# Moving the masked key copies of a retention layer from VectorE to ScalarE, with a shorter routing

**Profiler page.** One profiled execution on the slowest core, in us unless ns is written; L12 is line 12 of the kernel. 1 busy time (PEld: TensorE's weight loads), 2 busy tenths in 40 slices (PEclk: granted clock), 3 DMA queues, 4 the chain that ended last, 5 costly groups with the idle time before them and its releaser, 6 DMA issues.

```text
span 435.4 us, 12458 instructions
## 1 busy us (share of the span) xinstructions
PE 253.9 (58%) x4062; PEld 229.5 (53%) x4063; DVE 300.7 (69%) x774; ACT 210.9 (48%) x397; POOL 268.4 (62%) x253
## 2 busy tenths in 40 slices
PE   0687768876967675121468778787887876320000
PEld 0576657665856565010358778686886866320000
DVE  5687897888788974265046787787778778502982
ACT  1354362635343433271055876786787678212420
POOL 3342428586838684575002588888888888871692
PEclk9998896698588796555598999999999999585555
DMA  7235466473528621025766365675576461005642
GB/s 255 70 102 177 106 184 179 119 216 115 172 81 248 178 72 34 32 90 103 242 192 206 114 207 162 214 256 158 177 249 197 144 230 34 28 13 166 199 143 72
DMA packets 69721, 64.61 MB, mean 148 GB/s; under 512 B 7785, under 2 KB 53136, under 8 KB 69680
## 3 DMA queue, kind: packets, MB, share of 16 engines
q1 hardware_dynamic: 63920, 55.00, 41.7%
q0 software_dynamic: 4608, 8.54, 6.0%
q10 hardware_dynamic: 1152, 0.54, 0.6%
HBM read 31.30 MB, written 12.81 MB: 101 GB/s over the span
## 4 chain that ended last, share of the span: by engine, by line
PE 25%; issue 24%; DVE 19%; POOL 13%; ACT 7%; DMA 7%; DVEq 1%; SPq 1%; POOLq 1%; ACTq 0%
PE ps L557 12%; PE ps L566 5%; POOL routed_rows L1090 4%; DMA ca<-expert_outputs 3%; DVE hb L1001 3%; DVE ca L995 3%; PE ps L456 2%; POOL rstd L1070 2%; DVE ca L969 2%; ACT ca L681 2%; ACT turned L675 2%; POOL k L1078 1%; POOL k L1079 1%; PE ps L487 1%; DMA routed_rows<-rowb,slots 1%
## 5 line engine op out<-in xcount | busy, mean ns | idle before, releaser
L1119 POOL DMA_INDIRECT expert_outputs<-ob,oid x80 | 105.3, 1316 | 33.2 <-issue 20.2
L557 PE MATMUL ps<-xtT,wst 128*128 128x128 f32 x640 | 79.0, 284 | 19.4 <-DVE ca L969 15.7
L557 PEld LDWEIGHTS ps<-xtT,wst 128*128 128x128 f32 x640 | 76.3, 199 | 22.2 <-DVE xtT L963 12.6
L1090 POOL DMA_INDIRECT routed_rows<-rowb,slots x56 | 55.4, 990 | 38.3 <-issue 27.6
L600 ACT COPY turned<-ps 32x128 f32<-32x128 f32 x128 | 32.9, 257 | 66.4 <-PE ps L437 65.2
L566 PE MATMUL ps<-wdn,hb 128*128 x320 | 42.1, 288 | 24.0 <-DVE hb L1001 24.0
L456 PE MATMUL ps<-turned 128*128 128x128 f32 x256 | 49.9, 356 | 10.3 <-issue 7.9
L566 PEld LDWEIGHTS ps<-wdn,hb 128*128 128x128 f32 x320 | 39.3, 200 | 26.3 <-issue 26.2
L456 PEld LDWEIGHTS ps<-turned 128*128 128x128 f32 x256 | 43.3, 256 | 13.5 <-issue 9.8
L963 DVE COPY xtT<-ps 128x512 f32<-128x512 f32 x20 | 13.7, 684 | 32.5 <-PE ps L542 32.5
L1126 POOL TENSOR_SCALAR turn<-ca 128x1024 f32<-128x1024 f32 x20 | 21.5, 1103 | 18.9 <-DVE ca L989 18.9
(11 more groups left out here) (126 smaller groups left out, 595.8 us busy)
## 6 DMA issues: line engine op xcount, KB each, us to landing
wst<-wmf SPq DMA_DIRECT2D x80, 256.0 KB, 2.4
turned<-in_v_blocks SPq DMA_DIRECT2D x32, 256.0 KB, 2.8
xt<-routed_rows SPq DMA_DIRECT2D x80, 66.0 KB
xa<-in_x SPq DMA_DIRECT2D x8, 256.0 KB, 3.6
masked<-in_ctx SPq DMA_DIRECT2D x16, 128.0 KB, 3.7
cs<-in_ctx SPq DMA_DIRECT2D x32, 64.0 KB, 2.5
masked<-expert_outputs SPq DMA_DIRECT2D x8, 256.0 KB, 3.4
ca<-expert_outputs SPq DMA_DIRECT2D x8, 256.0 KB, 4.0
```

What stands on the lines that cost most here:

```text
L557: mm = pe.matmul(ps[:, 2 * q + k, (2 * i + c) * P:(2 * i + c + 1) * P], wst[p][:, w:w + P], xtT[h][:, (2 * q + i) * P:(2 * q + i + 1) * P] ...
L1090: pool.indirect_dma_start(xg, bass.IndirectOffsetOnAxis(ap=slots[is_last(R)][:, c:c + 1], axis=0), rowbs[is_last(R)][:, c * ROW:(c + 1) * ...
L1119: pool.indirect_dma_start(yg, bass.IndirectOffsetOnAxis(ap=oid[par][:, t:t + 1], axis=0), ob[:, t * P:(t + 1) * P], None, bounds_check=K * ...
```

**Starting point.**

- median of 3 runs: 437.84 us
- the profiled execution's own time: 437.23 us
- its span in the trace: 435.4 us
- VectorE (DVE) busy: 300.7 us (69%)
- GpSimd (POOL) busy: 268.4 us (62%)
- TensorE matmuls (PE) busy: 253.9 us (58%)
- ScalarE (ACT) busy: 210.9 us (48%)

**Task.**

```python
def retention_forward(Q, K, V):
    q = _xpos(split(Q, HEAD), downscale=False)
    k = _xpos(split(K, HEAD), downscale=True)
    v = split(V, HEAD)
    scores = jnp.einsum('bhsd,bhtd->bhst', q, k) * D[None]   # D: causal, with decay
    out = jnp.einsum('bhst,bhtd->bhsd', scores, v)
...
# the expert layer
scores = jnp.einsum('btd,nd->btn', x, router_w) + router_bias
topv, topi = jax.lax.top_k(scores, TOPK)
weights = jax.nn.softmax(topv, axis=-1)
mag = jnp.einsum('td,ndh->tnh', fx, bank_mag)
freq = jnp.einsum('td,ndh->tnh', fx, bank_freq)
hidden = jnp.tanh(mag) * jnp.cos(jax.nn.softplus(freq) + 0.1 + bank_phase[None, :, :])
out_all = jnp.einsum('tnh,nhd->tnd', hidden, bank_down)
... # the two chosen rows, weighted, then an RMS norm
x = x + _L0_xattn_ref(_layernorm(x, axis=-1), ctx_1024, ctx_1024)
x = x + _L0_ffn_ref(_layernorm(x, axis=-1), ...)
```

**Change tried.** ScalarE writes the four masked key copies, one instruction per copy, with the mask as a scale per partition; VectorE no longer does. In the routing the one-hot compare reads the integer indices directly, the reduction writes integer slots directly, the running count is kept in bfloat16 alone, and GpSimd writes the row numbers into the row buffer.

```diff
 (ScalarE)
+            def take_k(m, i):
+                act.wait_ge(s["k_turned"], m + 1)
+                wait(act, s["scores_done"], m - 1)
+                spread = kT[i % 2].rearrange("p (c j t) -> p j c t", c=CHUNKS, j=JH)
+                for j in range(JH):
+                    ins = act.activation(spread[:, j], PK.rearrange("p (c t) -> p c t", c=CHUNKS), ACT.Copy,
+                                         scale=cst[:, C_HEAD + HEAD * j:C_HEAD + HEAD * j + 1])
+                ins.then_inc(s["k_copied"], 1)
...
                     if more:
                         take_q(n + 1, (i + 1) % 4)
+                        take_k(n + 1, (i + 1) % 4)
 (VectorE)
-            def take_k(m, i):
-                dve.wait_ge(s["k_turned"], m + 1)
-                wait(dve, s["scores_done"], m - 1)
-                dve.tensor_tensor(kT[i % 2].rearrange("p (c j t) -> p c j t", c=CHUNKS, j=JH),
-                                  PK.rearrange("p (c t) -> p c t", c=CHUNKS).unsqueeze(2).to_broadcast([P, CHUNKS, JH, CHUNK]),
-                                  cst[:, C_HEAD:C_HEAD + 32:HEAD].unsqueeze(1).unsqueeze(3).to_broadcast([P, CHUNKS, JH, CHUNK]),
-                                  ALU.mult).then_inc(s["k_copied"], 1)
...
-                dve.tensor_copy(ixf[:, :].rearrange("p (b k) -> p b k", k=K), mi3[:, :, 0:K]).then_inc(s["ixf_done"], 1)
...
-                dve.wait_ge(s["ixf_done"], R + 1)
                 dve.tensor_tensor(oh4, iota.to_broadcast([P, GRP, K, E]),
-                                  ixf[:, :].rearrange("p (b k) -> p b k", k=K).unsqueeze(3).to_broadcast([P, GRP, K, E]),
+                                  mi3[:, :, 0:K].unsqueeze(3).to_broadcast([P, GRP, K, E]),
                                   ALU.is_equal).then_inc(s["oh_done"], 1)
...
-                dve.tensor_tensor(macc[:, :], macc[:, :], msum[:, :], ALU.add).then_inc(s["macc_done"], 1)
+                dve.wait_ge(s["macc_copied"], R + 1)
+                wait(dve, s["pos_done"], R + 1)
+                dve.tensor_tensor(macc[:, :], macc[:, :], msum[:, :], ALU.add).then_inc(s["macc_copied"], 1)
                 dve.wait_ge(s["prod_done"], R + 1)
-                dve.tensor_reduce(slf[:, :], prod[:, :].rearrange("p (c e) -> p c e", e=E), AX.X,
-                                  ALU.add).then_inc(s["slf_done"], 1)
...
-                dve.tensor_copy(macc_b[:, :], macc[:, :]).then_inc(s["macc_copied"], 1)
...
-                dve.tensor_copy(slots[is_last(R)][:, :], slf[:, :]).then_inc(s["slot_done"], 1)
-                dve.tensor_copy(rowb[:, :].rearrange("p (c w) -> p c w", w=ROW)[:, :, P].bitcast(I32),
-                                batch(rowid, R, GRP * K)).then_inc(s["row_id"], 1)
+                    dve.tensor_reduce(slots[is_last(R)][:, :], prod[:, :].rearrange("p (c e) -> p c e", e=E), AX.X,
+                                      ALU.add).then_inc(s["slot_done"], 1)
 (GpSimd, at the head of each group's scatter)
+                    if not is_last(R):
+                        wait(pool, s["rows_scattered"], 16 * GRP * K * R)
+                    pool.tensor_copy(rowbs[is_last(R)][:, :].rearrange("p (c w) -> p c w", w=ROW)[:, :, P].bitcast(I32),
+                                     batch(rowid, R, GRP * K)).then_inc(s["row_id"], 1)
```

More of the change, by code:

```diff
@@ L168, in build @@
         mx8, mi8 = sb("mx8", GRP * 8), sb("mi8", GRP * 8, U32)
-        ixf = sb("ixf", GRP * K)
         oh = sb("oh", GRP * K * E)
         msel = sb("msel", GRP * E, BF16)
-        posb, prod, slf = sb("posb", GRP * E), sb("prod", GRP * K * E), sb("slf", GRP * K)
+        posb, prod = sb("posb", GRP * E), sb("prod", GRP * K * E)
         slots = [sb(n, GRP * K, I32) for n in ("slots", "last_slots")]
-        msum, macc = sb("msum", E), sb("macc", E)
-        macc_b = sb("macc_b", E, BF16)
+        msum, macc = sb("msum", E), sb("macc", E, BF16)
         v12 = sb("v12", B * K)
@@ L220, in build @@
             xln_done xln_turned xln_copied logits_done
-            lg_done max_done maxi_done ixf_done oh_done sel_done pos_done posb_done prod_done slf_done slot_done
-            row_copied row_id msum_done macc_done macc_copied rows_scattered v12_done
+            lg_done max_done maxi_done oh_done sel_done pos_done posb_done prod_done slot_done
+            row_copied row_id msum_done macc_copied rows_scattered v12_done
             cnt_done tab tab_ready scores_apart ratio_done eps_done fills_done pad_ready
@@ L499, in positions @@
                 pe.matmul(P_POS.rearrange("p (b e) -> p b e", e=E), ones_b[:, :],
-                          macc_b[:, :].unsqueeze(1).to_broadcast([P, GRP, E]), start=False, stop=True).then_inc(s["pos_done"], 1)
+                          macc[:, :].unsqueeze(1).to_broadcast([P, GRP, E]), start=False, stop=True).then_inc(s["pos_done"], 1)
             pe.wait_ge(s["rw_copied"], 1)
@@ L523, in _ @@
             pe.wait_ge(s["macc_copied"], NG + 1)
-            pe.matmul(P_CNT, ones_b[:, :], macc_b[:, :], start=True, stop=True).then_inc(s["cnt_done"], 1)
+            pe.matmul(P_CNT, ones_b[:, :], macc[:, :], start=True, stop=True).then_inc(s["cnt_done"], 1)
             pe.wait_ge(s["chosen_done"], 1)
@@ L630, in _ @@
             act.wait_ge(s["zero_ready"], ZEROED)
+            act.wait_ge(s["consts_in"], 16)
             for i in range(GRP):
@@ L633, in _ @@
             take_q(0, 0)
+            take_k(0, 0)
             def body(G):
@@ L727, in _ @@
                 dve.memset(t[:, :], 0.0).then_inc(s["zero_ready"], 1)
-            dve.memset(macc[:, :], 0.0).then_inc(s["macc_done"], 1)
-            dve.memset(macc_b[:, :], 0.0).then_inc(s["macc_copied"], 1)
+            dve.memset(macc[:, :], 0.0).then_inc(s["macc_copied"], 1)
             dve.memset(zero16[:, :], 0.0).then_inc(s["zero_ready"], 1)
@@ L861, in place @@
                 dve.wait_ge(s["msum_done"], R + 1)
-                dve.wait_ge(s["macc_done"], R + 1)
-                dve.tensor_tensor(macc[:, :], macc[:, :], msum[:, :], ALU.add).then_inc(s["macc_done"], 1)
+                dve.wait_ge(s["macc_copied"], R + 1)
+                wait(dve, s["pos_done"], R + 1)
+                dve.tensor_tensor(macc[:, :], macc[:, :], msum[:, :], ALU.add).then_inc(s["macc_copied"], 1)
                 dve.wait_ge(s["prod_done"], R + 1)
-                dve.tensor_reduce(slf[:, :], prod[:, :].rearrange("p (c e) -> p c e", e=E), AX.X,
-                                  ALU.add).then_inc(s["slf_done"], 1)
-                dve.wait_ge(s["macc_done"], R + 2)
-                dve.tensor_copy(macc_b[:, :], macc[:, :]).then_inc(s["macc_copied"], 1)
-                dve.wait_ge(s["slf_done"], R + 1)
-                rowb = rowbs[is_last(R)]
                 if not is_last(R):
                     wait(dve, s["rows_scattered"], 16 * GRP * K * R)
-                dve.tensor_copy(slots[is_last(R)][:, :], slf[:, :]).then_inc(s["slot_done"], 1)
-                dve.tensor_copy(rowb[:, :].rearrange("p (c w) -> p c w", w=ROW)[:, :, P].bitcast(I32),
-                                batch(rowid, R, GRP * K)).then_inc(s["row_id"], 1)
-            take_k(0, 0)
+                with nc.allow_low_precision(reason="whole numbers below 2 ** 24"):
+                    dve.tensor_reduce(slots[is_last(R)][:, :], prod[:, :].rearrange("p (c e) -> p c e", e=E), AX.X,
+                                      ALU.add).then_inc(s["slot_done"], 1)
             take_state(0, 0)
@@ L886, in body @@
                         if not (isinstance(G, int) and n + 1 >= B):
-                            take_k(n + 1, (i + 1) % 4)
                             take_state(n + 1, (i + 1) % 4)
@@ L1094, in _ @@
             pool.wait_ge(s["zero_ready"], ZEROED)
+            pool.wait_ge(s["small_in"], 64)
             roots(-1)
```

**Estimate beforehand.** VectorE was taken to limit the attention stage; of 3.5 us per group taken off it, a ScalarE loop of 19 to 20 us against 21 left about 1 us, 8 us in all: 430 us, range 420 to 441 us.

**Effect.** Change in run time: +2.8%.

The changed kernel takes 450.83 us (median of 4 runs, 448.37 to 452.6) against 437.62 us before (median of 4): 1.0279 times as long, with a 95% interval of 1.0224 to 1.0334. For two of them the four times are given singly, since two of the four lie more than 1.5% above the fastest of their kernel and count as slow runs. The profiled execution took 452.6 us, the longest of the four, with a span of 450.7 us.

What follows compares the result with a forecast made beforehand.

Steps and rivals of the forecast that it cites:

- VectorE limits the attention stage: Attention stage: VectorE is the limit, busy 18.36 us and 17.35 us in a group of four batches of about 21 us.
- 3.5 us per group of four batches: VectorE, attention stage: 2.7 us of key copies and about 0.8 us of routing come off; at most 24 us over seven groups.
- the two groups read: Attention stage: two profiled groups of four batches, about 21 us each, with VectorE busy 18.36 us and 17.35 us.
- a batch's loop through ScalarE: Attention stage: scores 1.13, transposes 0.35, query copies 1.04, key copies 1.5 us and three handovers of about 0.15: 4.5 us.
- the comparison of loops: Attention stage: 18 us a group plus one to two for the third batch's ScalarE block, 19 to 20 us against 21.
- forecast gain of about 1 us per group: Attention stage: what remains of VectorE's 3.5 us relief per group, 8 us in all.
- a slower kernel only with a low clock and key copies of 0.49 us: ScalarE's loop passes 5.2 us per batch and the kernel ends at about 445 us; slower by over 2% had chance 0.17.
- the four small operations taken off VectorE: Routing: index cast, slot cast, cast of the running count and row numbers, 0.17 to 0.25 us each, about 0.8 us per group.

**Why the prediction was wrong.**

The main cause: on ScalarE the four key copies come after the four query copies, and the next batch's scores need both, so the loop scores, transposes, query copies, key copies, scores became the limit of every batch in which nothing else is. It is 1.14 us of key copies longer: the first batches went from 3.7 and 3.5 us to 4.7 us. Moving only the key copies, with routing and start as before, took 448.56 us against 438.08 us (ratio 1.0216, 1.0161 to 1.0272), and the stretch from first to last query copy was 157.6 us, as in the full change (157.3 us), against 144.5 us before. With the key copies back on VectorE and all else of the change kept, that stretch was 146.3 us.

- The forecast held that VectorE limits the attention stage and that 3.5 us per group of four batches come off it. The size of the relief was right (300.7 to 277.8 us busy over the run), and so, in the main, was the limit in the middle of the stage, though 2.2 of the 6.3 us that VectorE was idle in the two groups read were waits for TensorE and GpSimd. The relief went into waiting: between 60 and 160 us VectorE waited 10.8 us for scores ahead of its causal mask, against 2.6 us before.
- The forecast put a batch's loop through ScalarE at 4.5 us, with 1.5 us for four key copies and 1.13 us for the score matmuls. One key copy was put at 0.37 us and measured 0.368 us, but the four overlap and take 1.14 us together. In the batches where nothing else waits, the loop is 3.6 us with score matmuls of 1.13 us, and 4.6 to 4.7 us with score matmuls of 2.05 us. That 4.5 us is so near the second is luck: the key copies were 0.36 us too long in it and the score matmuls 0.92 us too short. The Trainium skill, "ScalarE: Activation LUTs", section "What ACT_TABLE_LOAD costs", has the price for a scaled activation with one per-partition operand: 186 + 93 ns plus 0.833 ns per element, and 93 ns less for each one that follows another; an estimate by that page is 386 ns for one and 386 + 3 x 293 ns = 1.27 us for four in a row, and the trace is near it and somewhat below (368 ns, and 1.14 us).
- The step that failed is the comparison of loops: 19 to 20 us per group after, against 21 us before, for seven groups. The 21 us were read from two groups in the middle. From query copy to query copy the first seven groups before took 13.9, 16.9, 17.4, 21.0, 20.3, 22.4 and 22.5 us, and the last three batches 10.0 us. At the two ends, with 2.6 to 3.9 us a batch, VectorE was not the limit (it was busy 8.2 of the 12 us from 12 to 24 us) and the kernel before ran its own, shorter loop, with the key copy on VectorE beside the query copy. A loop of 3.6 to 4.7 us loses there, and these two stretches cost 4.5 and 6.0 us.
- In the middle 24 batches the forecast gain of about 1 us per group did not come: 122.8 us against 120.6 us. The forecast saw the key copies ahead of the scores alone. They also stand ahead of ScalarE's copy of the rows for the logits: between 60 and 160 us TensorE waited 7.5 us for that copy, against 2.3 us before, and in two middle stretches it ran at a granted clock of 0.50 and 0.58, where it had been 0.91 and 0.63. With three spare matmuls added to each batch, which lifted the clock, the kernel with the key copies alone on ScalarE took 119.1 us for these batches in place of 123.1 us, so the clock has a part there; what the logits' wait took no run shows.
- The forecast saw a slower kernel only with a low clock and key copies of 0.49 us, in a loop of more than 5.2 us (by its own terms that loop is 4.9 us with score matmuls of 1.13 us, and 5.9 us with 2.05 us). The clock did matter, but with short copies, and the change itself brought it on. TensorE waits 0.5 to 1.4 us ahead of a batch's scores in the longer loop, and in three of the first four batches and three of the last four its score matmuls take 2.05 us. With three spare matmuls in that wait, the kernel with the key copies alone on ScalarE ran batches of 3.65 us in place of 4.67 us and took 441.7 us in place of 448.56 us; the ratios, 1.0149 (1.0041 to 1.0257) and 1.0216, leave the exact share open. In late stretches the 2.05 us go with a granted clock of 0.50, that is 1.2 GHz of 2.4. The Trainium skill, "TensorE: Matmul & The Clock Gate", "Part 1: The HAM clock gate", says that the clock is set by how busy the engine has lately been; the run with the spare matmuls agrees, with 1.13 us in place of 2.05 us.
- The forecast took ScalarE to be free enough, with 9 us of work in 21: its busy time was not the trouble in the first group. Four such copies done for nobody, with the key copies on VectorE, left that group at 14.0 us. Over the whole run that kernel took 443.41 us (ratio 1.0153, 1.0098 to 1.0209), with two of its runs at 437.18 and 442.56 us and two at 444.26 and 447.54 us, so whether the work itself is free stays open; where its trace lost time, in the last batches (13.5 us for three in place of 10.0), TensorE waited for the copy of the logits' rows behind it.
- Missed altogether: the change also made GpSimd wait for four small loads at its start. This holds back the first norm, and the first query copy comes at 17.8 us in place of 15.1 us. With the wait moved down to the first use, it comes at 14.98 us, and the kernel took 447.69 us against 450.83 us (the intervals of the ratios overlap). The row numbers' copy on GpSimd costs about 2 us in the series of scatters that ends the stage, by the trace. With the key copies back on VectorE the kernel was 4 to 5 us slower than before, at 442.98 us, which these two together would make; the four small operations taken off VectorE show no gain.

**What to carry to other kernels.**

Before work is moved from a full engine to an idle one, follow the dependency loop, not the busy time: what the idle engine already does in that loop is added in series. Read the price of one step from the stretches where the old limit did not hold, at the ends of a stage as well as in its middle, since a new loop loses there what it can at best win elsewhere. And a loop that makes TensorE wait longer can also make its matmuls slower.

**What the runs showed that was not expected.**

With the key copies alone on ScalarE, adding three matmuls per batch made the loop shorter by 1.02 us (4.67 to 3.65 us). In the first 24 us the granted clock reads 1.00 in the table of stretches, although the score matmuls there take the same 2.05 us as at 0.50 later (after the change; the clock is the third number from the end); in that stretch the matmul's own length tells more than the column.

```profile
12.00:24.00 12.00, 4.71 (x60) 3.60 (x60) 6.99 (x19) 5.31 (x18) 5.53 (x8) 1.00 0.21 60
...
165.00:175.00 10.00, 8.54 (x136) 7.65 (x128) 4.00 (x24) 3.49 (x13) 6.62 (x7) 0.50 0.27 78
```

Taking four small operations of 0.17 to 0.25 us per group off VectorE did not shorten batches 4 to 28, which VectorE limits: 120.2 us with the key copies back, against 120.6 us before.
